# Two expert mixtures: slot tables from matmuls, blocks gathered from token rows, outputs scattered to token order, bias product behind the bodies

**Profiler page.** How to read it: one execution, slowest core, us unless ns; L and a number is a source line. 1 busy time by engine, 2 the same in 40 slices (tenths; PEclk the granted TensorE clock), 3 DMA queues, 4 the chain that set the end, 5 groups by cost and what they waited for, 6 DMA issues and landing times.

```text
span 1050.1 us, 17816 instructions
## 1 busy us (share of the span) xinstructions
PE 837.4 (80%) x4353; PEld 694.5 (66%) x4353; DVE 475.8 (45%) x1381; ACT 247.5 (24%) x715; POOL 264.9 (25%) x255
## 2 busy tenths in 40 slices
PE   4959999889999829946997686289943869899997
PEld 3748887767896718845874465178832656688886
DVE  5028653256555541125658435312226452255554
ACT  2315321279871203320012121023221111000000
POOL 2048877158887040031000000400030002000000
PEclk9969999999999858986998888589975969899999
DMA  6966656356543039930000000389930000599995
GB/s 185 221 171 170 159 133 155 99 139 177 128 112 86 8 90 311 310 114 24 1 1 1 0 1 1 113 292 320 326 105 19 1 0 24 176 295 303 307 314 176
DMA packets 121048, 146.15 MB, mean 139 GB/s; under 512 B 38330, under 2 KB 87161, under 8 KB 121005
## 3 DMA queue, kind: packets, MB, share of 16 engines
q1 hardware_dynamic: 66299, 82.34, 25.0%
q0 software_dynamic: 27104, 27.77, 11.3%
q10 hardware_dynamic: 27602, 35.54, 10.6%
HBM read 119.49 MB, written 25.88 MB: 138 GB/s over the span
## 4 chain that ended last, share of the span: by engine, by line
PE 58%; POOL 11%; DVE 10%; issue 7%; DMA 6%; ACT 3%; DVEq 3%; ACTq 1%; SPq 0%; POOLq 0%; PEldq 0%
PE PS L849 22%; POOL arena L576 7%; PE PS L1055 6%; PE PS L1044 6%; PE PS L895 5%; PE PS L905 4%; PE PS L1073 4%; POOL arena L555 2%; POOL moe_slots L545 2%; DMA relation_table<-arena 1%; DMA arena<-in_L_ffn_w2s 1%; PE PS L1272 1%; DVE bst L1368 1%; DMA moe_slots<-XN,slot 1%; PE PS L1151 1%
## 5 line engine op out<-in xcount | busy, mean ns | idle before, releaser
L576 POOL DMA_INDIRECT arena<-relation_table,GI x160 | 195.8, 1224 | 136.9 <-issue 136.9
L849 PE MATMUL PS<-arena,XT 128*125 128x256 f32 x768 | 172.7, 387 | 9.7 <-DMA arena<-in_L_ffn_w2s 5.0
L849 PEld LDWEIGHTS PS<-arena,XT 128*125 128x125 f32 x768 | 146.6, 192 | 35.3 <-issue 12.3
L895 PE MATMUL PS<-arena 125*125 125x313 bf16 x720 | 127.7, 305 | 8.9 <-ACT arena L671 6.1
L1533 DVE TENSOR_SCALAR arena<-io,EF 125x625 bf16<-125x625 f16 x180 | 78.2, 435 | 73.6 <-PE PS L905 31.3
L895 PEld LDWEIGHTS PS<-arena 125*125 125x125 bf16 x720 | 90.2, 138 | 29.9 <-ACT arena L671 12.6
L1984 DVE SCALAR_TENSOR_TENSOR arena<-PS,arena 125x256 f32<-125x256 f32 x152 | 73.7, 485 | 69.7 <-PE PS L849 64.8
L905 PE MATMUL PS<-arena 125*125 x360 | 100.3, 394 | 3.1 <-DVE arena L1539 1.9
L671 ACT ACTIVATE arena<-arena,WP 125x125 bf16<-125x125 f32 x270 | 84.8, 391 | 16.3 <-DVE arena L1535 14.9
L545 POOL DMA_INDIRECT moe_slots<-XN,slot x20 | 23.8, 1192 | 226.5 <-DVEq L1653 221.0
L1044 PE MATMUL PS<-arena 128*128 128x128 f32 x576 | 75.0, 286 | 5.2 <-DVE arena L1679 5.2
(11 more groups left out here) (381 smaller groups left out, 958.4 us busy)
## 6 DMA issues: line engine op xcount, KB each, us to landing
arena<-in_L_ffn_w SPq DMA_DIRECT2D x42, 512.0 KB, 6.1
arena<-in_L_ffn_w2s SPq DMA_DIRECT2D x76, 256.0 KB, 4.1
arena<-in_L_ffn_w2s ACTq DMA_DIRECT2D x76, 256.0 KB, 4.0
arena<-in_L_ffn_W SPq DMA_DIRECT2D x30, 512.0 KB, 5.4
relation_table<-arena ACTq DMA_DIRECT2D x40, 240.0 KB
moe_slots<-zrow SPq DMA_DIRECT2D x54, 128.0 KB
arena<-moe_slots SPq DMA_DIRECT2D x36, 128.0 KB, 4.2
moe_slots<-arena ACTq DMA_DIRECT2D x36, 128.0 KB, 5.5
```

Of the source, the lines that this page charges most:

```text
L576: pool.indirect_dma_start(out=MSG[:, c, :], out_offset=None, in_=tables[layer], in_offset=bass.IndirectOffsetOnAxis(ap=GI[:, c:c + 1], axi ...
L849: last = pe.matmul(dst, XT[:, k, rows(t)], w[:, k, :] if n is None else w[:, k, n], start=start and k == 0, stop=stop_ and k == KD - 1, sk ...
L895: last = pe.matmul(PS[0:P, bank, 0:c1 - c0], OHB[:, b, i, 0:P], OHS[:, b, c0:c1], start=False, stop=False, skip_group_check=True)
```

**Starting point.**

| | us |
|---|---|
| median of the timed runs | 1054.3 |
| the profiled execution | 1051.87 |
| its span | 1050.1 |
| busy in the span: TensorE, VectorE, ScalarE, GpSimd | 837.4, 475.8, 247.5, 264.9 |
| first mixture: end of the gate products, first expert product, last copy of an output | 361.3, 396.4, 459.3 |
| second mixture: the same three | 650.0, 687.5, 772.4 |
| bodies run in the first and in the second mixture | 5, 7 |
| a block's rows, load of 128 KB to landing (median) | 4.2 |
| VectorE per tile behind the bodies: sum, layer norm (1.05 + 0.43 + 0.18 + 0.13 + 0.41, with gaps) | about 2.4 |

**Task.**

```python
def _L2_ffn_ref(x, gate_w, gate_b, w1, b1, w2, b2, gamma, beta):   # E = 16, K = 2
    gate_logits = x @ gate_w + gate_b
    topk_vals, topk_idx = jax.lax.top_k(gate_logits, K)
    topk_w = jax.nn.softmax(topk_vals, axis=-1)
    h = jax.nn.relu(jnp.einsum('bsh,ehf->bsef', x, w1) + b1)
    expert_out = jnp.einsum('bsef,efh->bseh', h, w2) + b2
    sel = jnp.take_along_axis(expert_out, topk_idx[:, :, :, None], axis=2)
    moe = jnp.sum(topk_w[..., None] * sel, axis=2)
    y = x + moe
    ...
x = x + _L0_gnn_ref(_layernorm(x, axis=-1), ...)
x = x + _L0_ffn_ref(_layernorm(x, axis=-1)[None], ...)[0]   # E = 8, gelu, both weights 1
x = x + _L1_gnn_ref(_layernorm(x, axis=-1), ...)
x = x + _L1_ffn_ref(_layernorm(x, axis=-1)[None], ...)[0]
x = x + _L2_gnn_ref(_layernorm(x, axis=-1), ...)
x = x + _L2_ffn_ref(_layernorm(x, axis=-1)[None], ...)[0]
...
```

**Change tried.** The rows are stored once in token order (`token_rows`). VectorE turns the slots into one-hot matrices, and TensorE multiplies them into two tables: for each block and each of its 128 places, the row that sits there, and the row of `expert_rows` to which its output goes (a place without a row points behind the end, where nothing is read). GpSimd gathers each block from `token_rows` by the first table and scatters its output by the second, one indirect transfer each, in the loop over bodies. After the last body plain loads bring each tile's two outputs. The one-hots of the choices are made in one instruction, the transposed edge counts come behind the routing's matmuls instead of ahead of them, the bias product and its sum come behind the bodies, and the zeroing is gone. Empty experts get no block.

```diff
-    slots = {tag: nc.dram_tensor(tag + "slots", (MAXB * BS, D), F32).ap() for tag in ("moe0_", "moe2_")}
+    token_rows = {tag: nc.dram_tensor(tag + "token_rows", (N, D), F32).ap() for tag in ("moe0_", "moe2_")}
+    expert_rows = {tag: nc.dram_tensor(tag + "expert_rows", (2 * N + BS, D), F32).ap() for tag in ("moe0_", "moe2_")}
...
+        def collect_rows(eng, tag, bodies_done, tiles):
+
+            for b in range(UB):
+                eng.wait_ge(sem(f"y_stored{b}"), bodies_done * 16 + 16)
+            rows = expert_rows[tag][0:2 * N].rearrange("(k t p) d -> p k t d", k=2, p=P)
+            for t in tiles:
+                for p0, p1 in ((0, SPLIT), (SPLIT, P)):
+                    eng.dma_start(YG[p0:p1, :, t, :], rows[p0:p1, :, t]).then_inc(sem(f"collected{t}"), 16)
...
 # SyncE
-                        if c % 2 == 0 and c // 2 < MAXB:
-                            zero_block(("moe0_", "moe2_")[layer], c // 2)
...
+                for t in range(NT):
+                    sp.wait_ge(sem("xn_ready"), NT * fi + t + 1)
+                    for p0, p1 in ((0, SPLIT), (SPLIT, P)):
+                        sp.dma_start(rows[p0:p1, t], XN[p0:p1, t, :]).then_inc(sem("rows_stored"), 16)
...
-                    load_tokens(0)
-                    load_tokens(1)
                     load_w2(0)
-                    load_tokens(2)
                     load_w1(2)
                     load_w2(1)
                     load_w2(2)
+                collect_rows(sp, tag, n + before, (0, 2, 4))
...
 # GpSimd
+                def gather(rows, b):
+                    pool.indirect_dma_start(
+                        out=XB[:, b, :], out_offset=None, in_=token_rows[tag],
+                        in_offset=bass.IndirectOffsetOnAxis(ap=rows, axis=0)).then_inc(sem(f"x_block_in{b}"), 16)
+
+                def scatter(c, b):
+                    pool.tensor_copy(staged[:, 1, b:b + 1], target_of[:, bass.ds(c, 1)])
+                    pool.drain()
+                    pool.indirect_dma_start(
+                        out=expert_rows[tag], out_offset=bass.IndirectOffsetOnAxis(ap=staged[:, 1, b:b + 1], axis=0),
+                        in_=YB[:, b, :], in_offset=None).then_inc(sem(f"y_stored{b}"), 16)
...
-                for k in range(2):
-                    for t in range(NT):
-                            out=slots[tag], out_offset=bass.IndirectOffsetOnAxis(ap=slot[:, k, t:t + 1], axis=0),
-                            in_=XN[:, t, :], in_offset=None).then_inc(sem("dispatched"), 16)
...
+                for b in range(UB):
+                    gather(token_of[:, b:b + 1], b)
...
+                with pool.Fori(0, n - 1) as i:
+                    for b in range(UB):
+
+                        pool.wait_ge(sem(f"xb_free{b}"), i + before + 2)
+                        pool.tensor_copy(staged[:, 0, b:b + 1], token_of[:, bass.ds(i * UB + (UB + b), 1)])
+                        pool.drain()
+                        gather(staged[:, 0, b:b + 1], b)
+                    for b in range(UB):
+
+                        pool.wait_ge(sem(f"y_out{b}"), i + before + 2)
+                        scatter(i * UB + b, b)
                 for b in range(UB):
-                for t in range(NT):
-                    for k in range(2):
-                            out=YG[:, k, t, :], out_offset=None, in_=slots[tag],
-                            in_offset=bass.IndirectOffsetOnAxis(ap=slot[:, k, t:t + 1], axis=0)).then_inc(sem(f"collected{t}"), 16)
+                    pool.wait_ge(sem(f"y_out{b}"), n + before + 1)
+                    scatter((n - 1) * UB + b, b)
...
 # ScalarE
-                        act.wait_ge(sem(f"y_out{b}"), i + before + 2)
-                        act.dma_start(yv[bass.ds(i * UB + b, 1)].rearrange("e p d -> p e d"),
-                                      YB[:, b].rearrange("p (e d) -> p e d", e=1)).then_inc(sem(f"y_stored{b}"), 16)
+                collect_rows(act, tag, n + before, (1, 3))
...
 # TensorE
-                if not second:
-                    transposed_counts()
-
                 pe.wait_ge(sem("chosen"), second + 1)
...
+                pe.wait_ge(sem("bias_operands"), 2 * second + 1)
+                for t in range(NT):
+                    last = pe.transpose(PS[0:ne, 7 if t < NT - 1 else 4, rows(t % 4)], GW[:, t, 0:ne], ident[0:P, 0:P])
+                last.then_inc(sem("bias_mm"), 1)
+                if not second:
+                    transposed_counts()
+
+                for i in range(2 * NT):
+                    pe.wait_ge(sem("slot_one_hots"), 2 * NT * second + i + 1)
+                    last = pe.matmul(PS[:, 5, 0:2 * MAXB], in_row[:, i, :], block_rows[:, i].rearrange("p j b -> p (j b)"),
+                                     start=(i == 0), stop=(i == 2 * NT - 1), skip_group_check=True)
+                last.then_inc(sem("table_mm"), 1)
...
+                pe.wait_ge(sem("b2_in"), 16 * (second + 1))
+                for t in range(NT):
+                    pe.matmul(PS[0:P, t, 0:D], GWT[0:ne, rows(t)], B2[0:ne, :], start=True, stop=True).then_inc(sem("bias_mm"), 1)
...
 # VectorE
-                for k in range(2):
-                    for t in range(NT):
-                        v.tensor_scalar(one_hot[:, k, t, 0:ne], ioleaf[0:P, 0:ne], gidf[:, t, k:k + 1], None, ALU.is_equal)
+                v.tensor_tensor(hots, ioleaf[0:P, 0:ne].unsqueeze(1).unsqueeze(1).to_broadcast([P, 2, NT, ne]), by_choice(gidf[:]), ALU.is_equal)
...
-                v.tensor_scalar(blocks[:, 0, 0:ne], blocksi[:, 0:ne], 1.0, None, ALU.max)
+                v.tensor_copy(blocks[:, 0, 0:ne], blocksi[:, 0:ne])
...
                 v.tensor_copy(slot[:], slotf[:])
-                v.drain().then_inc(sem("routed"), 1)
+                v.drain()
+                v.tensor_scalar(slot_block, slot[:], 7, None, ALU.arith_shift_right)
+                v.drain()
+                v.tensor_copy(slot_div, slot_block.rearrange("p k t -> p (k t)"))
+                v.drain()
+                v.scalar_tensor_tensor(out=slot_mod, in0=slot_div, scalar=-float(BS), in1=slotf[:].rearrange("p k t -> p (k t)"), op0=ALU.mult, op1=ALU.add)
+                v.tensor_tensor(in_block, ioleaf[0:P, 0:MAXB].unsqueeze(1).to_broadcast([P, 2 * NT, MAXB]),
+                                slot_div.unsqueeze(2).to_broadcast([P, 2 * NT, MAXB]), ALU.is_equal)
+                v.drain()
+                v.tensor_tensor(target, rows_of[:, 1].rearrange("p k t -> p (k t)"), slot_mod, ALU.subtract)
+                v.tensor_tensor(block_rows[:, :, 0, :], in_block, rows_of[:, 0].rearrange("p k t -> p (k t)").unsqueeze(2).to_broadcast([P, 2 * NT, MAXB]), ALU.mult)
+                v.drain()
+                v.tensor_tensor(block_rows[:, :, 1, :], in_block, target.unsqueeze(2).to_broadcast([P, 2 * NT, MAXB]), ALU.mult)
+                v.drain()
+                for i in range(2 * NT):
+                    v.tensor_scalar(in_row[:, i, :], io16[:, 0:BS], slot_mod[:, i:i + 1], None, ALU.is_equal).then_inc(sem("slot_one_hots"), 1)
+                v.wait_ge(sem("table_mm"), second + 1)
+                v.tensor_copy(token_of, PS[:, 5, 0:MAXB])
+                v.tensor_scalar(target_of, PS[:, 5, MAXB:2 * MAXB], nodecol[:, 0:1], float(2 * N), ALU.add, ALU.add)
+                v.drain().then_inc(sem("block_tables"), 1)
...
+                for t in range(NT):
+                    v.wait_ge(sem("bias_mm"), (NT + 1) * second + 2 + t)
+                    v.tensor_tensor(total[:, t, :], PS[0:P, t, 0:D], base[:, t, :], ALU.add)
+                v.drain()
```

More of the change, by code:

```diff
@@ L163, in build @@
         slot = sb("slot", [P, 2, NT], I32)
+        rows_i = sb("rows_i", [P, 2, 2, NT], I32)
+        rows_of = sb("rows_of", [P, 2, 2, NT])
         bexi = sb("bexi", [1, MAXB + 2], I32)
-        zrow = sb("zrow", [128, D])
         ARENA = 25040
@@ L222, in build @@
         bodies = view(13800, [1, MAXB // UB])
+        in_block = view(17000, [P, 2 * NT, MAXB], F16)
+        block_rows = view(17150, [P, 2 * NT, 2, MAXB], F16)
+        in_row = view(17450, [P, 2 * NT, BS], F16)
+        GWK = view(18100, [P, 2, NT, E2])
+        token_of = view(18300, [BS, MAXB], I32)
+        target_of = view(18330, [BS, MAXB], I32)
+        staged = view(18360, [BS, 2, UB], I32)
+        slot_block = view(18370, [P, 2, NT], I32)
+        slot_div = view(18380, [P, 2 * NT])
+        slot_mod = view(18390, [P, 2 * NT])
+        target = view(18400, [P, 2 * NT])
         Y = view(0, [P, 4, NT, D])
@@ L341, in mixture_bodies @@
         def mixture_bodies(eng, second):
-            n = eng.value_load(bexi[0:1, MAXB:MAXB + 1], min_val=1, max_val=MAXB // UB)
-            before = eng.value_load(bexi[0:1, MAXB + 1:MAXB + 2], min_val=1, max_val=MAXB // UB) if second else 0
+            n = eng.value_load(bexi[0:1, MAXB:MAXB + 1], min_val=4, max_val=MAXB // UB)
+            before = eng.value_load(bexi[0:1, MAXB + 1:MAXB + 2], min_val=4, max_val=MAXB // UB) if second else 0
             return n, before
@@ L423, in _ @@
```

(123 more changed lines are left out.)

3 lines of the change are left out of this document (removed).

**Effect.** Slower: a run takes 7.2% more time than it did.

The change makes the kernel slower: 1130.24 us median (1127.88 to 1133.98, 4 runs) beside 1054.51 us on the same chip, a ratio of 1.0723 (95% interval 1.0687 to 1.0758). The profiled executions have spans of 1130.3 and 1050.1 us, and their difference, 80.2 us, can be laid out by stage. Each stage is read from the traces: where the gate products end, where the first expert product starts, where VectorE starts the copy of the last output, and where the transposes of the fourth of the five tiles start that the next layer works on. The differences are those of the rounded times.

What follows compares the result with a forecast made beforehand. Both mixtures were taken as chains with one engine busy at a time, bodies bound by TensorE at 12.0 us. Sum: 1054.3 - 28 (ahead) - 4 (behind) - 1 (zeroing) + 12 (bodies), about 1033 us; 1015 to 1050 in 8 of 10 cases.

Steps and rivals of the forecast that it cites:

- What GpSimd's six transfers cost in a body: In the bodies: six indirect transfers at 2.1 us apiece, 12.6 us plus the loop's turn; 1 us given back per body, 12 us.
- The way to the other side: In the bodies: transfers at 2.6 us or more pace a body at 16 us, giving back 48 us, about 1069 us; slower 0.09.
- Ahead of the bodies: Gate products to first expert product: two gathers and a landing replace ten scatters, landing and load; 14 us less per mixture, 28 together.
- the first gather's landing: Ahead of the bodies: a landing of about 4 us after two gathers of 1.5 us.
- the transposed counts: Ahead of the bodies: they leave the chain's front, about 4 us, and hide behind VectorE's table; the slot table costs 4 to 5 us.
- Behind the bodies: Last copy to last tile's sum: one scatter, its landing and plain loads, VectorE pacing at 2.4 us a tile; 2 us less per mixture.
- the bias is hidden: Behind the bodies: the bias sum hides behind the scatter.
- The zeroing: Dropping the zeroing gives perhaps 1 us.

**Why the prediction was wrong.**

The main cause of the measured outcome: on GpSimd, the drain between the copy of a table column and the indirect transfer waits until the transfer ahead of it has landed. The six transfers of a body (three gathers, three scatters), which could have followed each other at 1.3 us, each start 0.8 us after the landing of the one ahead: 3.2 us apart without other traffic and up to 7.4 us apart beside the weights' loads, so that a body takes 22 us in place of 12. With a semaphore of the copy in the drain's place, the kernel took 1063.3 us, where the kernel after takes 1130.2. With the copies moved to VectorE and the drain kept, it took 1137.9 us (one run); with the drain then taken out too, and the scatters' order kept by a wait, 1052.4 us; with the scatters freed of that order as well, 1019.5 us, 3.4% faster than the kernel before.

Point by point:

- *What GpSimd's six transfers cost in a body.* Here the prediction failed. It took 1.5 us from transfers that stood one behind the other with nothing between them, added a copy, a drain and a wait as if they were instructions of a fixed price, came to 2.1 us, and allowed 12 us in all. Measured: a turn of the loop of 25 to 27 us in the steady part, some 4.3 us for a transfer (22 us is the mean of all bodies; the first one's gathers stand ahead of the loop), and 95 us more in the bodies of both mixtures (47.3 + 47.9), although there is one body less. The copy with a semaphore in the drain's place does cost about what was forecast: two gathers 2.0 us apart.
- *The way to the other side.* The prediction named GpSimd pacing the body as the strongest way to a slower kernel. That was the right place, but it was sized at 2.6 us a transfer and 1069 us. The mechanism was taken for an instruction's cost, and so it was too small. A transfer's landing could be read from the trace of the kernel before (3.9 us at the median for its scatters, 4.0 for its gathers). Six of these are 24 us for a body, twice TensorE's 12; that the drain waits for them was not to be read there.
- *Ahead of the bodies, 28 us less forecast, 22.4 measured* (10.0 and 12.4). The mechanism was right. The mis-sized term is the first gather's landing: 8.0 and 7.1 us beside the first weights' loads, where about 4 had been taken. In the second mixture the tables also cost 2.1 us that were not given back (16.2 us from the gate products to the first gather, where the first scatter stood 14.1 us behind them before): the transposed counts, which were to pay for the tables, stand in the first mixture alone.
- *Behind the bodies, 4 us less forecast, 2.8 us more measured* (0.9 and 1.9). VectorE does set the pace there, at 2.2 us a tile, and the bias is hidden; but GpSimd was behind with its scatters, at 3.2 us each. With the drains and the scatters' order gone, these parts took 4.1 and 4.2 us less than before.
- *The zeroing, 1 us less forecast.* The part up to the first mixture's gate products was 3.1 us longer in the profiled execution, and 0.7 to 5.7 us longer in those of the experiments. The cause stays open.
- *Not in the sum:* blocks of experts without rows are no longer made, which takes one body of 12 us from the second mixture. It stood in the diff, as the maximum with 1 that is gone, but the sum still counted 12 bodies. It is read from the counts of bodies (12 and 11), not from a run of its own.
- *What the rest was worth.* In the profiled execution of the kernel without drains and without the scatters' order, the parts ahead of the bodies took 23.0 us less than before, those behind them 8.2 less, and the bodies 12.3 less, 11.0 of it in the second mixture, with its one body less. The stretches that hold neither mixture took 14.6 us more, for which no cause was looked for. So about a third of the gain of 35 us is the body that is gone and not the new way of moving rows.

One other reading was open: that VectorE, working in SBUF, keeps GpSimd from writing its descriptors. The timeline after speaks against it: at the end of the first mixture VectorE is idle from 502.6 to 513.4 us, and the transfers that GpSimd issues at 503.47 and 506.67 are 3.2 us apart, as were those ahead of them. With the drain alone taken out, VectorE's work stayed as it was, and the gathers followed each other at 1.3 us. The Trainium skill, "SBUF — State Buffer", section "Who interferes with whom", describes such a lock of a port pair that VectorE and GpSimd share; in these bodies it is not what spaces the transfers.

**What to carry to other kernels.**

Price a drain by what is in flight on its engine: behind an indirect transfer of GpSimd it cost that transfer's landing here, and it turned a queue of transfers into a chain. Where a transfer's indices have to be copied first, let another engine copy them and signal by a semaphore, and let nothing but waits for real hazards stand between transfers. When such a fence goes, ask what else it kept in order: here it was writes to shared spare rows, whose order, kept by a wait, still cost 33 us until each block of a body had spare rows of its own.

**What the runs showed of the hardware.**

- GpSimd's drain waited for the landing of an indirect transfer issued ahead of it, not for the end of that instruction: the instruction shows 0.98 us, and 57 of the loop's 58 successions start 0.77 to 0.83 us after the landing, which took 2.4 us without other traffic and up to 6.7 us beside weight loads. Start to start that is 3.2 to 7.4 us. Without the drain, transfers followed at 1.3 us. The Trainium skill, "Perfetto Trace Analysis", section "DMA Instruction — SWDGE (GPSIMD)", says that the profiled end of such an instruction marks the last descriptor written and not the data moved; the trace agrees (0.98 us against a median landing of 3.4 us for gathers).
- From the kernel after to the one without drains and scatter order, where transfers overlap each other, landing times grew (gathers from 3.4 to 5.8 us at the median, scatters from 3.2 to 5.6), while the time of the kernel fell from 1130 to 1019 us.
- TensorE's granted clock, as a mean over the first mixture's bodies, was 0.77, between its two levels (0.5 and 1, which are 1.2 and 2.4 GHz), where the engine stood idle for 8.6 to 8.9 us ahead of three of the five bodies and for shorter times in between; with those gaps gone, in the kernel without drains and scatter order, it was 0.97.
